# Last stage of a graph layer: selection by a search over the bits of the weights, chosen nodes packed by one-hot products, 15 tiles through the layers

## The edit

In the last stage:

- Layer norm runs in two halves of 15 tiles, its scaling is done by ScalarE, and all 30 tiles are normalised before anything enters the layers.
- TensorE spreads the 3750 weights so that each partition sees half of them (64 partitions per half). VectorE then searches the 1874th largest weight digit by digit: six rounds, each one comparison of 1920 weights with a trial value that differs by partition, a 64-column product that adds the two halves, and a few operations on a single column.
- Prefix products give each chosen node a slot. Per tile a one-hot matrix (chosen node to slot) is built, and two products with it (one for each half of the features) pack the chosen nodes densely; ScalarE and VectorE each copy one of the two to a column that they load into a register first.
- 15 packed tiles go through the layers in five groups.
- GpSimd scatters node numbers and weights to memory by slot, gathers the base rows back from the output by slot, and scatters the results to the output rows, with one indirect transfer for each tile.

In the setup the statistics of tiles 6 to 29 are moved ahead of the `dst weights`, the logits start one tile later, and the small product is issued in the middle of the ninth tile.

```diff
-        STATIC_TILES, SHIFT_AFTER, ER_FROM = 10, 7, 2
+        STATIC_TILES, SHIFT_IN, ER_FROM = 10, 8, 3
...
+            dve.wait_ge(x_in[1], 16)
+            stats(X_SPLIT[1], NODE_TILES)
+            marks["variance 1"] = done[0]
             dve.wait_ge(attn_in[1], 16)
             for k in range(2):
                 then(dve.tensor_tensor(prod, conv[:, k, :, 0:HEAD_DIM], attn[:, 1], ALU.mult))
                 then(dve.tensor_reduce(conv_er[:, k], prod, AX.X, ALU.add))
             marks["dst weights"] = done[0]
-
-            dve.wait_ge(x_in[1], 16)
-            stats(X_SPLIT[1], NODE_TILES)
-            marks["variance 1"] = done[0]
+            norm_factors(X_SPLIT[1], NODE_TILES, 2)
             search_rows(PART_TILES, 2 * PART_TILES)
             rows_to_gather(1)
-            norm_factors(X_SPLIT[1], NODE_TILES, 2)
...
-        LN_PARTS = ((0, GROUP_TILES), (GROUP_TILES, 3 * GROUP_TILES), (3 * GROUP_TILES, NODE_TILES))
+        LN_PARTS = ((0, NODE_TILES // 2), (NODE_TILES // 2, NODE_TILES))
+        SLOT_TILES = -(-SELECTED // P)
+        SHIFTS = (26, 20, 14, 8, 2, 0)
...
+                to_float(trial[:], digit_at[:, 0:1])
+                dve.wait_ge(w_spread, 1)
+                for i, shift in enumerate(SHIFTS):
+                    then(dve.tensor_scalar(junk[:], spread, trial[:].bitcast(f32), None, ALU.is_ge, ALU.add, accum_out=count[:]))
+                    marks["count %d" % i] = done[0]
...
+                    dve.wait_ge(counts_psum, i + 1)
+                    digits = DIGITS if shift else LAST_DIGITS
+                    then(dve.tensor_scalar(junk_digits[:, 1:digits], psum[:, COUNTS, 1:digits], float(SELECTED), None, ALU.is_ge, ALU.add,
+                                           accum_out=digit[:]))
...
+                        then(dve.tensor_scalar(digit_bits[:], digit[:], float(2 ** shift), None, ALU.mult))
+                        if i + 1 < len(SHIFTS):
+                            then(dve.tensor_tensor(trial[:], trial_base[:], digit_bits[:], ALU.bitwise_xor))
...
+                    for t in range(part * ONEHOT_TILES, (part + 1) * ONEHOT_TILES):
+                        at = dve.value_load(base_i[0:1, t:t + 1], min_val=0, max_val=SELECTED)
+                        dve.wait_ge(packed_psum, t + 1)
+                        if t:
+                            dve.wait_ge(packed_v, t)
+                        dve.tensor_copy(packed[:, 1, ds(at, P)], psum[:, PACK_V[t % RING], 0:P]).then_inc(packed_v, 1)
...
+                for t in range(NODE_TILES):            # scalar engine
+                    at = act.value_load(base_i[0:1, t:t + 1], min_val=0, max_val=SELECTED)
+                    act.wait_ge(packed_psum, t + 1)
+                    if t:
+                        act.wait_ge(packed_a, t)
+                    nc.scalar.copy(packed[:, 0, ds(at, P)], psum[:, PACK_A[t % RING], 0:P]).then_inc(packed_a, 1)
...
+                    for k, banks in enumerate((PACK_A, PACK_V)):   # tensor engine
+                        last = nc.tensor.matmul(psum[:, banks[t % RING], 0:P], xn2[:, t, k * P:(k + 1) * P], spots[:, t],
+                                                start=True, stop=True)
+                    last.then_inc(packed_psum, 1)
...
+                pe.wait_ge(packed_a, NODE_TILES)
+                pe.wait_ge(packed_v, NODE_TILES)
+                for c in range(HID_TILES):
+                    first_layer(0, c)
+                for g in range(SLOT_GROUPS):
+                    if g + 1 < SLOT_GROUPS:
+                        for c in range(2):
+                            first_layer(g + 1, c)
+                    pe.wait_ge(h_ready, HID_TILES * (g + 1))
                     for j in range(GROUP_TILES):
...
+                        second_layer(g, j)
+                    if g + 1 < SLOT_GROUPS:
+                        for c in range(2, HID_TILES):
+                            first_layer(g + 1, c)
...
+                for j in range(SLOT_TILES):            # GpSimd
+                    n = rows_of(j)
+                    pool.wait_ge(out_ready, j + 1)
+                    pool.indirect_dma_start(out=out, out_offset=bass.IndirectOffsetOnAxis(ap=slot_node[0:n, j:j + 1], axis=0),
+                                            in_=y_all[0:n, j], in_offset=None,
+                                            bounds_check=NODES - 1, oob_is_err=False).then_inc(out_stored, 16)
```

More of the change, by code:

```diff
@@ L601, in tile @@
                         transposes(t + 1, 1 - u)
+                    if r == 3 and isinstance(t, int) and t == SHIFT_IN:
+                        pe.wait_ge(setup_done, marks["firsts"])
+                        pe.wait_ge(logit_ready, ER_GROUPS)
+                        nc.tensor.matmul(psum[:, KIND_BANK, 0:NODE_TILES], ident[:, 1:P + 1], first_f[:], start=True, stop=False)
+                        nc.tensor.matmul(psum[:, KIND_BANK, 0:NODE_TILES - 1], from_first[:], first_f[0:1, 1:NODE_TILES],
+                                         start=False, stop=True).then_inc(shift_psum, 1)
             transposes(0, 0)
@@ L1223, in gps_layer @@
         held.close()
[L1224 to L1227, removed]
+        LN_PARTS = ((0, NODE_TILES // 2), (NODE_TILES // 2, NODE_TILES))
+        SLOT_TILES = -(-SELECTED // P)
+        SLOT_PAD = SLOT_TILES * P
+        SLOT_GROUPS = SLOT_TILES // GROUP_TILES
+        HALF = NODE_TILES // 2
+        DIGITS = P // 2
+        SHIFTS = (26, 20, 14, 8, 2, 0)
+        LAST_DIGITS = 4
+        SIGN = -2 ** 31
+        PACK_A, PACK_V, H_RING = (0, 1, 2), (3, 6, 7), 4
+        RING = len(PACK_A)
+        COUNTS, PREFIX, H_BANK = 4, 5, 4
+        ONEHOT_TILES = 5
+        BASE_PARTS = 3
+        BASE_TILES = NODE_TILES // BASE_PARTS
+        assert SLOT_TILES % GROUP_TILES == 0 and NODE_TILES % (2 * ONEHOT_TILES) == 0
+        tail_step, ln2_std, xn2_ready, wts_in, small_in = sem("tail_step"), sem("ln2_std"), sem("xn2_ready"), sem("wts_in"), sem("small_in")
+        tail_const, w_spread, counts_psum, prefix_psum = sem("tail_const"), sem("w_spread"), sem("counts_psum"), sem("prefix_psum")
+        spots_ready, packed_psum, packed_a, packed_v = sem("spots_ready"), sem("packed_psum"), sem("packed_a"), sem("packed_v")
+        h_psum, h_ready, y_psum, y_ready = (sem(n) for n in ("h_psum", "h_ready", "y_psum", "y_ready"))
+        slots_stored, slots_in, base_stored = sem("slots_stored"), sem("slots_in"), sem("base_stored")
+        base_in = [sem("base_in%d" % j) for j in range(SLOT_TILES)]
         out_ready, out_stored = sem("out_ready"), sem("out_stored")
-        LN_PARTS = ((0, GROUP_TILES), (GROUP_TILES, 3 * GROUP_TILES), (3 * GROUP_TILES, NODE_TILES))
-        OUT_TILES = 5
+        slots = dram("slots", (SLOT_PAD, 2))
         with ExitStack() as st:
@@ new lines, in gps_layer @@
+            trial_base = sb("trial_base", [P, 1], i32, st)
+            found_bits = sb("found_bits", [P, 1], i32, st)
+            digit_bits = sb("digit_bits", [P, 1], i32, st)
+            flip = sb("flip", [P, 1], i32, st)
+            count = sb("count", [P, 1], f32, st)
+            digit = sb("digit", [P, 1], f32, st)
+            junk = sb("junk", [P, HALF * P], bf16, st)
+            junk_digits = sb("junk_digits", [P, DIGITS], f32, st)
+            over = sb("over", [P, 2, NODE_TILES], f32, st)
@@ L1268, in _, with divide @@
                 x_heads = flat_x.rearrange("p (t d) -> p t d", d=HEAD_DIM)
-                then(dve.tensor_scalar(rden[:], heads[:, :, HEAD_DIM], 1e-30, None, ALU.max))
-                then(dve.reciprocal(rden[:], rden[:]))
-                for part, (lo, hi) in enumerate(LN_PARTS):
+                def divide(lo, hi):
                     hs = slice(lo * HEADS, hi * HEADS)
@@ L1275, in _, with add_heads, variance @@
                                            rden[:, hs].unsqueeze(2).to_broadcast([P, (hi - lo) * HEADS, HEAD_DIM]), ALU.mult))
+                def add_heads(lo, hi):
+                    hs = slice(lo * HEADS, hi * HEADS)
                     then(dve.tensor_tensor(x_heads[:, hs], x_heads[:, hs], heads[:, hs, 0:HEAD_DIM], ALU.add))
[L1277 to L1280, removed]
+                def variance(part):
+                    lo, hi = LN_PARTS[part]
+                    for t in range(lo, hi):
+                        dve.bn_stats(bn[:, t], x_res[:, t]).then_inc(tail_step, 1)
                     done[0] += hi - lo
@@ L1283, in _, with norm_factors @@
                     moments(dve, then, lo, hi)
-                    marks["variance %d" % part] = done[0]
+                    marks["variance2 %d" % part] = done[0]
+                def norm_factors(part):
+                    lo, hi = LN_PARTS[part]
                     dve.wait_ge(ln2_std, part + 1)
                     then(dve.reciprocal(ln_rstd[:, lo:hi], ln_rstd[:, lo:hi]))
[L1287 to L1291, removed]
@@ L1303, in _ @@
[L1303 to L1335, removed]
@@ new lines, in norm_factors, with weights @@
```

(198 more changed lines are left out.)

191 lines of the change are left out of this document (104 added, 87 removed).

## What the kernel has to compute

```python
def ffn(x, wr, br, w1, b1, w2, b2):            # x is layernorm(x)[None]; b = 1, s = 3750
    weights = (jnp.einsum('bsd,do->bso', x, wr) + br)[..., 0]
    k = int(0.5 * s)                           # 1875
    _, idx = jax.lax.top_k(weights, k)
    sel_idx = idx[:, :k - 1]                   # 1874 nodes; of equal weights the lower index
    sel = jnp.take_along_axis(x, sel_idx[:, :, None], axis=1)
    h = jax.nn.gelu(jnp.einsum('bkd,dh->bkh', sel, w1) + b1)      # h: 1024 columns
    y = jnp.einsum('bkh,hd->bkd', h, w2) + b2
    y = y * jnp.take_along_axis(weights, sel_idx, axis=1)[..., None]
    return jnp.zeros_like(x).at[batch_idx, sel_idx].set(y) + x
x = x + ffn(layernorm(x)[None], ...)[0]
```

## Baseline

| what | value |
|---|---|
| time, median of 3 runs | 1824.26 us (1823.61 to 1825.47) |
| the profiled execution: its own time / its span | 1827.47 us / 1825.5 us |
| PE busy | 1541.3 us, 84% |
| PEld busy | 1113.3 us, 61% |
| DVE busy | 1315.5 us, 72% |
| ACT busy | 499.3 us, 27% |
| POOL busy | 970.3 us, 53% |
| chain that ended last: DVE L1315, L1317 | 4%, 3% of the span |
| chain that ended last: PE L1436, L1449 | 2%, 1% of the span |
| last DMA issue of the output | 1821.45 us |

### Its profile

The page is one execution under the profiler, slowest core; times in us unless marked ns, Lnnn a source line. Parts: engine busy times, 40 slices in busy tenths (PEclk is TensorE's granted clock), DMA queues, the critical chain, the costliest instruction groups (busy, mean ns, idle before and its releaser), DMA issues. The chain is left out here.

```text
span 1825.5 us, 23775 instructions
## 1 busy us (share of the span) xinstructions
PE 1541.3 (84%) x6536; PEld 1113.3 (61%) x6537; DVE 1315.5 (72%) x2767; ACT 499.3 (27%) x1201; POOL 970.3 (53%) x1021
## 2 busy tenths in 40 slices
PE   6999990677779787898889989979898998699996
PEld 4888880454446465565566656756666676467775
DVE  8556999676766677667776677856666666587998
ACT  2644440232322223222232222311111111233331
POOL 3434005577777777777777777756766763000000
PEclk9899995798989898999999999999999999899999
DMA  9965765344434444334334344333333331101000
GB/s 354 416 223 223 266 250 194 82 108 108 108 106 105 108 107 108 104 105 107 106 106 107 106 108 107 107 84 99 101 90 100 102 90 35 52 1 57 15 29 27
DMA packets 77382, 219.70 MB, mean 120 GB/s; under 512 B 30460, under 2 KB 37802, under 8 KB 71450
## 3 DMA queue, kind: packets, MB, share of 16 engines
q0 software_dynamic: 47552, 130.52, 26.4%
q1 hardware_dynamic: 25179, 54.62, 8.5%
q10 hardware_dynamic: 4608, 34.08, 4.6%
HBM read 164.95 MB, written 54.21 MB: 120 GB/s over the span
## 5 line engine op out<-in xcount | busy, mean ns | idle before, releaser
L726 POOL DMA_INDIRECT rows_mem<-features,feat_idx x945 | 899.3, 952 | 465.9 <-issue 281.8
L1085 PE MATMUL psum<-rows_mem,work 128*128 128x260 f32 x2760 | 739.7, 409 | 84.3 <-DVE rows_mem L822 47.1
L1085 PEld LDWEIGHTS psum<-rows_mem,work 128*128 128x128 f32 x2760 | 520.5, 199 | 224.0 <-DVE rows_mem L822 69.4
L822 DVE TENSOR_TENSOR rows_mem<-rows_mem,psum 128x3900 f32<-128x3900 f32 x63 | 264.2, 4194 | 0.0
L836 DVE SCALAR_TENSOR_TENSOR work<-psum,block_base,dst_f 128x1920 f32<-128x1920 f32 x92 | 203.6, 2213 | 36.8 <-issue 36.4
L591 PE MATMUL psum<-rows_mem 128*128 128x260 f32 x960 | 225.1, 390 | 1.4 <-ACT rows_mem L493 0.9
L591 PEld LDWEIGHTS psum<-rows_mem 128*128 128x128 f32 x960 | 181.6, 194 | 28.0 <-ACT rows_mem L493 1.3
L1133 PE MATMUL psum<-work,misc 128*128 128x512 f32 x240 | 122.2, 634 | 4.5 <-PE psum L1085 1.1
L1436 PE MATMUL psum<-xft,w 128*128 128x384 f32 x320 | 111.0, 507 | 8.3 <-ACT hid L1393 7.8
L1449 PE MATMUL psum<-w,hid 128*128 128x256 f32 x480 | 105.5, 380 | 0.7 <-ACT hid L1393 0.7
L981 ACT COPY pass_t<-psum 4x256 f32<-4x256 f32 x63 | 22.7, 361 | 301.3 <-PE psum L1050 301.3
(11 more groups left out here) (209 smaller groups left out, 1753.9 us busy)
## 6 DMA issues: line engine op xcount, KB each, us to landing
features<-rows_mem ACTq DMA_DIRECT2D x30, 1040.0 KB, 4.8
heads_of_runs<-work SPq DMA_DIRECT2D x1, 15120.0 KB, 72.9
work<-heads_of_runs SPq DMA_DIRECT2D x9, 1680.0 KB, 8.2
rows_mem<-features,feat_idx POOLq DMA_INDIRECT x945, 2.8
out<-y_all SPq DMA_DIRECT2D x5, 640.0 KB
x_res<-in_x SPq DMA_DIRECT2D x1, 3072.0 KB, 13.3
acc<-in_edges SPq DMA_DIRECT2D x1, 2362.5 KB, 51.2
rows_mem<-in_conv ACTq DMA_DIRECT2D x2, 1040.0 KB, 7.8
```

Of the source, the lines that this page charges most:

```text
L726: pool.indirect_dma_start(out=rows[0:real, u, c], out_offset=None, in_=features, in_offset=bass.IndirectOffsetOnAxis(ap=feat_idx[0:real, n ...
L822: dve.tensor_tensor(row4, row4, hc(ex).rearrange("p h c -> p c h").unsqueeze(3).to_broadcast([P, CHUNK_COLS, HEADS, HEAD_COLS]), ALU.mult) ...
L1085: last = nc.tensor.matmul(psum[:, bank, 0:ROW], onehot[:, z, c], rows[:, u, c], start=(c == 0), stop=(c == CHUNK_COLS - 1))
```

## Timing with the edit

New time over old: 0.9764, so faster.

The changed kernel takes 1781.11 us (median of 4 runs, 1779.11 to 1783.12) against 1823.97 us before: a ratio of 0.9764, 95% interval 0.9747 to 0.978, or 42.9 us less. Its profiled execution took 1779.48 us with a span of 1777.3 us.

A forecast was written before the change was run, and what follows sets the result against it. The last stage, 259 us of two parallel streams, was taken to become one serial chain of about 230 us, 29 us less; with 5 us from the setup the forecast was 1790 us, range 1771 to 1813 us.

The forecast's parts named there:

- what was parallel becomes serial: Last stage: layers on TensorE and comparisons on VectorE, side by side in 259 us, become one chain of about 230 us.
- normalise, statistics, two rounds of weights: Start of the last stage: division, addition and statistics of 30 tiles, with two rounds of weights, estimated at 46 us.
- spreading the weights on TensorE: Last stage, before the search: spreading the weights was put at 5 to 6 us.
- search, six rounds: Last stage: each round compares 1920 columns in 2.1 us plus about 1.6 us of short operations, 23 us for six.
- prefixes, slots, first one-hots: Last stage, between search and packing: put at 7 us.
- packing, to the first product of the layers: Last stage: 30 tiles, each a register load, a wait and a copy, at 1.1 us a tile, 33 us.
- layers, with a start at a lower clock: Last stage: five groups at 21.1 us, 106 us, plus 3 us for a start at a lower clock.
- The tail: End of the last stage: last combination, indirect scatter and landing, put at 6 us.
- GpSimd's scatters and gathers hide: Last stage: GpSimd's scatters and gathers end before the last groups of layers, so they add no time.
- The setup term: Setup: VectorE's 13.1 us wait for TensorE's small product should mostly go; given 5 us, passed on by VectorE's chain.

## Review

### Why the prediction was right, and where its terms missed

The forecast was 1790 us (1771 to 1813), faster by 34 us; measured were 1781.11 us, faster by 42.9 us (ratio 0.9764, interval 0.9747 to 0.978). The direction and the mechanism, two streams side by side that become one serial chain, held, and the time lies in the range. The forecast was 9 us too high by the medians and 14 us by the two traces, whose spans differ by 48.2 us: 11.5 us of that lie in the last stage (29 forecast, 40.5 measured) and 2.7 us ahead of it (5 forecast, 7.7 measured, of which 3.1 are within the scatter of the main stage).

**The main cause.** The last stage lasted as long as the longer of two streams side by side: ten groups of layers on TensorE, and VectorE's comparison of every weight with all others. No row shown ahead of the forecast gives their ends. In the trace of the kernel before (timelines of PE and of DVE) they are 1812.2 and 1821.0 us, 9 us apart:

```profile
1801.56 10.63 PE L1449 MATMUL psum<-w,hid 128*128 128x256 f32 x48 [0.67 <-ACT hid L1393]
```

```profile
1818.94 2.07 DVE L1334 SCALAR_TENSOR_TENSOR y_all<-y_all,chosen,x_res 128x256 f32<-128x256 f32 x5
```

With the comparisons taken out of the old kernel the stage went from 258.6 to 250.2 us, and the kernel to a ratio of 0.9966 (0.9952 to 0.998). With only half of the layers it stayed at 258.8 us, ratio 1.0002 (0.9985 to 1.002). With both cuts it fell to 160.2 us, in a single run. So neither cut alone is worth more than some 9 us, and the two together are worth 98. The change makes both, and that is the source of its gain. It pays for it by giving up the overlap: the selection has to be finished before the first packed tile can enter the layers. From the begin of the stage to the first product of the layers it now takes 104.4 us (1559.13 to 1663.54), the five groups take 104.7 us, the tail 9.1 us, together 218.2 us, 40.5 less than before.

The same can be put as a price and a return. With ten groups behind the packing in place of five (a single run) the kernel took 1886.65 us and the stage 321.6 us. That is 20.7 us for each added group, so nothing hides a group any more, and 63 us more than the stage before. The serial order therefore costs 63 us, the leaner selection already counted in, and dropping five groups gives back 103.4: the difference is the gain of 40.5 us in this stage.

**The step "what was parallel becomes serial"** was right, and the terms of the sum stand against the trace like this:

| term of the last stage | predicted us | measured us |
|---|---|---|
| normalise, statistics, two rounds of weights | 46 | 45.2 |
| spreading the weights on TensorE | 5 to 6 | 3.6 |
| search, six rounds | 23 | 22.9 |
| prefixes, slots, first one-hots | 7 | 4.9 |
| packing, to the first product of the layers | 33 | 27.8 |
| layers, with a start at a lower clock | 109 | 104.7 |
| last combination, scatter, landing | 6 | 9.1 |
| sum | about 230 | 218.2 |

**The mis-sized terms** are the packing and the layers. The packing was put at 1.1 us a tile, with no row that prices a register load; it took 27.8 us, 0.93 us a tile, and 0.83 us from copy to copy once it ran. The load with its run-time address is what can be saved in it: with a constant column the packing took 17.25 us in place of 27.77 (a single run), 10.5 us less or 0.35 us a tile, and TensorE's products then mostly set the pace, at 0.56 us a tile.
```profile
1605.00:1635.00 30.00, 7.75 (x42) 6.28 (x40) 22.45 (x74) 0.00 (x0) 0.00 (x0) 0.61 0.00 0
1635.00:1663.00 28.00, 21.31 (x120) 16.76 (x120) 13.08 (x38) 7.99 (x30) 19.22 (x20) 0.93 0.03 2
1663.00:1672.00 9.00, 8.46 (x26) 5.07 (x27) 8.67 (x4) 4.52 (x7) 8.09 (x4) 1.00 0.55 179
```

During the search TensorE worked 7.75 us of 30 and was granted 0.61 on average, much of it at its 1.2 GHz level. Over the packing it was 0.93, and 1.00 in the part of it from 1640.2 us on, and the first group of layers began at 1.00, 2.4 GHz. The Trainium skill, "TensorE: Matmul & The Clock Gate", section "What's actually happening", says that the throttled state is the default and that activity releases it; the trace agrees, 0.61 in the search and 1.00 from the first layer on.

**The tail**, put at 6 us for the last combination, the scatter and its landing, was 3 us longer: the last result row was combined at 1768.22 us, GpSimd's indirect scatter was issued from 1769.66 us for 1.44 us, and the span ended at 1777.3 us. The Trainium skill, "DMA: Bandwidth & Descriptors", section "Anatomy of one DMA — SWDGE (gpsimd) path", holds that the fixed cost of such a transfer lies mostly in the completion and not in the setup. No run here shows that share: the packets of this transfer moved from about 1771.7 to 1774.3 us, 2.0 us after its issue had begun, and it landed 4.9 us after its issue had begun. The last 2.8 us of the span show nothing of the kernel.

**The claim that GpSimd's scatters and gathers hide** was right. VectorE waited 15.7 us for the slot numbers and 4.3 us for the gathered rows, and 46.9 us for results of the layers; no transfer is on the chain that ended last until the last scatter.

**The setup term** was 5 us: VectorE's wait of 13.1 us for a small product of TensorE should mostly go, and VectorE's chain should pass that on. The first half missed, as 7.0 us of the wait stayed. With the setup part alone the old kernel took 1819.54 against 1822.49 us, ratio 0.9981 (0.9963 to 0.9999). In the changed kernel VectorE's comparisons ahead of that wait ended 2.5 us later (105.6 against 103.1 us), so the operation behind it came only 3.7 us earlier (112.83 against 116.48). The new order has a price of its own there: VectorE now stood 4.3 us for ScalarE's standard deviations of tiles 6 to 29, for which it had not waited before, and the last two batches of row numbers, by which the rows for those comparisons are gathered, came 5.1 and 4.5 us later (58.31 against 53.23 us, 63.93 against 59.41 us). That is the likely reason for the 2.5 us; no run tried it. The wait did shrink; what that is worth in time is small and not known better than 0.2 to 6.7 us. That the main stage would carry it on unchanged can't be separated from its own scatter of 1237.0 to 1242.7 us.

What stays open: no run took the search or the scatter of slots away alone. Their place on or off the chain is read from the trace, not tried.

### What to carry to other kernels

When two streams side by side end close together (here 9 us apart in a stage of 259), price a change by the pair: cutting one shows nothing or little, as the ratios 0.9966 and 1.0002 did here, and only cutting both moves the end. Giving up an overlap to halve the work pays if the serial head, the halved stream and the tail together are shorter than the longer stream was; here 104.4, 104.7 and 9.1 us stand against 258.6. With the stream left whole the same serial order lost 63 us. A copy to a column that is known only at run time should be priced with its register load; loading the columns ahead of the loop or in a batch is the next thing to try, and no run here tried it.

### What the runs showed of the hardware that was not expected

- A column loaded into a register for each of 30 copies cost 10.5 us (27.77 against 17.25 us in a single run that drops the load and the run-time address), though each copy is only 0.29 us on VectorE and 0.27 us on ScalarE, and though TensorE had its three banks of PSUM to run ahead in. The load itself took 0.30 us and the register operations behind it 0.19 us, on VectorE's sequencer.
- A comparison with a sum over the row costs about the same from PSUM as from SBUF, the memory on the core that holds the operands of the engines: 1920 columns took 2.218 us from PSUM in the changed kernel and 2.205 us from SBUF in the kernel before (groups by line and form, last stage):

```profile
L1315 DVE TENSOR_SCALAR_CACHE_REDUCE junk<-w_row,weight 128x1920 bf16<-128x1920 f32 x1 | 2.2, 2205 | 0.0
```

- The same main stage took 1237.0 to 1242.7 us in eight traces of eight kernels, each on one core: a spread of 5.7 us, more than the 3.5 us that the setup part measured.
